# Router logits from split fp16 halves instead of fp32, in a fused gated cross-attention and expert layer

## The chip, the cores and the metric

One core of a Trainium2 chip runs the whole program. The metric is device time in microseconds (us). The kernel before takes 742.02 us, the median of three runs that lie between 740.55 and 746.25 us. The engines are named as in the profile: PE (TensorE; PEld is its weight load), DVE (VectorE), ACT (ScalarE), POOL (GpSimd) and SP (SyncE, which only issues transfers here).

## The reference, cut to what matters

```python
# x: 4 x 1024 tokens of 256; ctx: 4 x 77; 16 heads; 8 experts, 2 per token
x = x + tanh(g_xattn) * cross_attention(layernorm(x), ctx, ctx)   # scores are abs(q.k)/4
xf = layernorm(x)
logits = xf @ w_router                          # 4096 x 256 by 256 x 8
probs = softmax(logits)
topk_w, topk_idx = top_k(probs, 2)
h = gelu(xf @ w1[e] + b1[e])                    # for the two chosen experts of a token
x = x + tanh(g_ffn) * sum_e weight_e * (h @ w2[e] + b2[e])
```

The change concerns the line with `logits` alone. Which two experts a token goes to is read off these logits, so they need more than the precision of one fp16 product.

## The kernel before, in words

The 4096 tokens are worked on in 16 pairs of two 128-row tiles. Stage one (about the first 290 us) is a software pipeline over the pairs. It is written out by hand for every engine as an `even(j)` and an `odd(j)` function; each engine runs its own list in order, and semaphores join them. In one step `even(j)` and `odd(j)` compute the scores of the two tiles of pair j, while pairs j-1 to j-4 are in later phases: softmax and values, output projection, second layer norm, routing. Meanwhile fp32 expert weights stream in and are split into an fp16 high half (ACT, line 776) and a low half (DVE, line 947). Stage two takes tiles of 256 routed rows and runs the expert layers, each product as three fp16 matmuls of halves (lines 1393 and 1415).

The part of a pair j that the change touches runs in `odd(j+3)`. PE turns the 256 normalised rows (`turn_rows`, transposes of line 1337) into one PSUM bank, TURN. ACT copies the bank to `x2_t` in fp32 (`copy_rows`, line 803). PE multiplies it with the 256 x 8 router weights (`router_logits`, line 1370): four fp32 matmuls, which the trace shows as eight with eight weight loads, since each fp32 product appears there as two. DVE copies the 16 logits of a row pair out of the PSUM bank ROUTE (`route(j, 1)`, line 960) and then chooses the two experts (lines 963 to 978).

Two orders matter. In `odd` DVE runs: statistics of the next input, row maxima (line 909), their splitting (915), softmax denominators (922), normalising the values (928), a low half of weights (947), adding the attention to the residual (991), its statistics (935, 941), and last the copy of the logits (960). And before the scores of the next even tile, PE waits in `score_banks_free` for that copy, because the scores overwrite ROUTE:

```python
ready(pe, x2t_sb, j - 3)
ready(pe, x2_sb, min(j - 2, PAIRS - 1))
ready(pe, xt_sb, min(j + 2, PAIRS - 1))
ready(pe, router, j - 3, ROUTER_OPS, 1)     # the copy of line 960
```

The last pairs are routed after the score loop, interleaved by hand with the first two tiles of the expert stage: the logits of pair 14 stand on PE between `turn_tile(1)` and `first_layer(1, second, 0)`, those of pair 15 between `first_layer(1, second, 2)` and `first_layer(1, second, 3)`. The plan of the expert stage (which tile goes to which expert, lines 1205 to 1257) follows on DVE when pair 15 has been placed.

In the trace x2_t is called x_t, the arena holds queries and keys, v_area and prob_t are values and probabilities (later they hold hidden halves and results), and xn_t holds expert rows.

Of the kernel before, what the change touches and what calls it, by code (L numbers as in the profile page):

```python
# [21 lines left out]
F16 = mybir.dt.float16  # L22
# [7 lines left out]
P = 128  # L30
# [4 lines left out]
E = 8  # L35
# [36 lines left out]
W_SCALE = 64.0  # L72

# [86 lines left out]
def setup_phase(nc, t, k):  # L160

    banks = k.banks
    with ExitStack() as ctx:
# [36 lines left out]
        tanh_sb = sem("tanh_sb")  # L200
# [13 lines left out]
        with nc.Block() as block:  # L214
# [107 lines left out]
            def _(dve):  # L322
# [60 lines left out]
                dve.tensor_scalar(k.gated_bo[:], bo_b[:], k.gates[:, 0:1], None, ALU.mult).then_inc(consts, 1)  # L383

# [79 lines left out]
def main_phase(nc, t, k, out, routed):  # L464
# [15 lines left out]
    with ExitStack() as ctx:  # L480
# [12 lines left out]
        x2_t = sb("x2_t", [P, KC, PAIR])  # L493
# [90 lines left out]
        with nc.Block() as block:  # L584
# [162 lines left out]
            def _(act):  # L747
# [40 lines left out]
                def route_exp(j):  # L788
                    ready(act, router, j, ROUTER_OPS, 4)
                    act.activation(l_exp[:], l_shift[:], ACT.Exp).then_inc(router_exp, 1)  # L790
# [9 lines left out]
                def copy_rows(j):  # L800
                    ready(act, x2t_ps, j)
                    ready(act, logit_ps, j - 1)
                    act.activation(x2_t[:].rearrange("p c n -> p (c n)"), TURN, ACT.Copy).then_inc(x2t_sb, 1)
# [94 lines left out]
            def _(dve):  # L898
# [87 lines left out]

                def add_attention(j):
                    x = x_res[:, j % 2]
                    ready(dve, wo_ps, j)
                    ready(dve, res_bo, j)  # L990
                    dve.scalar_tensor_tensor(x.rearrange("p t d -> p (t d)"), PROJ, k.gates[:, 0:1],
                                             x.rearrange("p t d -> p (t d)"), ALU.mult, ALU.add)\
                        .then_inc(x2_sb, 1)
                    ready(dve, x2_sb, j)
                    for tile in range(2):
                        statistics(1, stats2, x, j, tile)
                    aggregate(1, stats2, factors2, j)
# [149 lines left out]
                def odd(j):  # L1147
# [15 lines left out]
                    if token_tile(i - 2):  # L1163
                        normalise_attn(i - 2)
                    if exists(j):
                        low_half(j, 0)
# [17 lines left out]
                low_rows(1)  # L1184
                route(PAIRS - 2, 1)
# [5 lines left out]
                split_hidden(1, 1, 0)  # L1191
                route(PAIRS - 1, 1)
# [69 lines left out]
            def _(pe):  # L1262
                def score_banks_free(i):

                    if i == 0:
                        return
                    ready(pe, prob_abs, min(i, TILES) - 1)
                    j = (i - 1) // 2
                    if i % 2:
                        ready(pe, q_lo_sb, min(j + 1, PAIRS - 1), KC)  # L1270
                        ready(pe, ot_sb, min(j - 2, PAIRS - 1), KC)
                        ready(pe, places, j - 4, PLACE_OPS, 1)
                        if j - 4 == EARLY_PAIRS:
                            ready(pe, early_plan, 0)
                    else:
                        ready(pe, x2t_sb, j - 3)
                        ready(pe, x2_sb, min(j - 2, PAIRS - 1))
                        ready(pe, xt_sb, min(j + 2, PAIRS - 1))
                        ready(pe, router, j - 3, ROUTER_OPS, 1)
# [66 lines left out]
                def turn_attention(j):  # L1346
                    ready(pe, attn_sb, j, 2)
                    ready(pe, x2t_sb, j - 2)
# [16 lines left out]
                def router_logits(j):  # L1365
                    ready(pe, x2t_sb, j)
                    ready(pe, places, j - 1, PLACE_OPS, 1)
                    for tile in range(2):
                        for c in range(KC):
                            mm = pe.matmul(ROUTE[:, tile * E:(tile + 1) * E], x2_t[:, c, tile * P:(tile + 1) * P],  # L1370
                                           k.w_router[:, c], start=(c == 0), stop=(c == KC - 1))
# [143 lines left out]
                pe.wait_ge(x2t_sb, PAIRS)  # L1515
# [14 lines left out]
def gated_cross_attention_and_experts(nc, t, out):  # L1530
    k = Kept()
    with ExitStack() as ctx:
# [29 lines left out]
        with ExitStack() as attn_ctx:  # L1562
# [20 lines left out]
            k.w_router = sba("w_router", [P, KC, E])  # L1583
            k.gated_bo = sba("gated_bo", [P, D])
# [41 lines left out]
```

## Time and profile before

| | before |
|---|---|
| median of 3 runs (range) | 742.02 us (740.55 to 746.25) |
| the profiled execution | 745.57 us, of which the traced span is 743.8 us |
| PE, PEld busy | 692.9 us (93%), 624.9 us (84%) |
| DVE busy | 483.4 us (65%) |
| ACT, POOL busy | 342.8 us (46%), 312.6 us (42%) |
| mean granted TensorE clock | 0.966 of full speed |
| chain that ended last, by engine | PE 57%, DVE 3%, issue 2%, ACT 1%, DMA 1% |

Busy time is an average over stages with different limits. PE's matmuls are pipelined and their ends are modelled, so for PE the distance from one start to the next tells more than the durations. A line of the timeline gives start, length, engine, line, operation, output<-inputs and count; what stands in square brackets is the idle time of that engine just before, and what ended it.

### The profile page before, as it was taken

The page shows a single profiled execution, that of the slowest core. Times are in us where ns is not written, and L with a number is a line of the kernel's source. Part 1 is how long each engine was busy: PE and PEld are TensorE (multiplying, and loading weights), DVE is VectorE, ACT ScalarE, POOL GpSimd, SP SyncE. Part 2 cuts the span into 40 slices and gives each one's busy share as a digit, 9 for nine tenths or more (in the row PEclk, how much of TensorE's full clock was granted, in tenths as well). Part 3 has the DMA queues.
Part 4 walks back from the last instruction along what each step waited for, and adds up shares of the span by engine and source line. Part 5 has one row for each costly group of instructions (what it writes and reads, how often), then busy time and mean ns, then how long its engine had stood idle before and what let it go on. Part 6 is the DMA issues. An engine that isn't in the chain of part 4 may idle for free.

```text
span 743.8 us, 21390 instructions
## 1 busy us (share of the span) xinstructions
PE 692.9 (93%) x6687; PEld 624.9 (84%) x6688; DVE 483.4 (65%) x1246; ACT 342.8 (46%) x702; POOL 312.6 (42%) x423
## 2 busy tenths in 40 slices
PE   4469999999999999889999999999999999999992
PEld 3358999999999998669989989998998998999882
DVE  5345787888787876685655755665665565566551
ACT  1145877777777776533423432432342343233230
POOL 5422357767776554652322332332332233233233
PEclk9658999999999999999999999999999999999997
DMA  3142435454544444226323323222332332333222
GB/s 111 17 134 87 143 122 182 142 172 145 179 152 157 131 159 158 89 59 164 56 46 57 43 46 55 43 50 50 45 55 43 57 43 49 52 43 52 51 29 29
DMA packets 57400, 65.05 MB, mean 87 GB/s; under 512 B 8853, under 2 KB 53054, under 8 KB 57217
## 3 DMA queue, kind: packets, MB, share of 16 engines
q1 hardware_dynamic: 42585, 45.08, 20.2%
q0 software_dynamic: 14656, 19.21, 15.6%
q8 instruction: 34, 0.56, 0.3%
q14 instruction: 21, 0.17, 0.1%
q10 hardware_dynamic: 104, 0.04, 0.0%
HBM read 38.34 MB, written 25.54 MB: 86 GB/s over the span
## 4 chain that ended last, share of the span: by engine, by line
PE 57%; DVE 3%; issue 2%; ACT 1%; DMA 1%; POOL 0%; DVEq 0%; SPq 0%; ACTq 0%; POOLq 0%
PE banks L1393 26%; PE banks L1415 26%; PE banks L1405 2%; PE banks L1329 1%; PE banks L1356 1%; DMA out_dram<-prob_t,meta 1%; DMA x_row<-routed 0%; PE banks L1370 0%; DVE prob L1075 0%; POOL out_dram L725 0%; DVE xn_t L1082 0%; DVE v_area L1077 0%; ACT attn_t L796 0%; ACT prob_t L765 0%; DVE top L909 0%
## 5 line engine op out<-in xcount | busy, mean ns | idle before, releaser
L809 ACT ACTIVATE stage<-banks,bias_t 128x256 f32<-128x256 f32 x312 | 130.5, 470 | 262.6 <-PE banks L1393 262.6
L1393 PE MATMUL banks<-xn_t,w_hi 128*128 128x256 f16 x1248 | 208.5, 274 | 4.8 <-DVE xn_t L1082 4.8
L725 POOL DMA_INDIRECT out_dram<-prob_t,meta x78 | 123.3, 1581 | 194.8 <-DVE prob_t L1097 179.9
L1393 PE MATMUL banks<-xn_t,w_lo 128*128 128x256 f16 x624 | 171.1, 274 | 0.0
L1415 PE MATMUL banks<-w_hi,prob 128*128 x624 | 170.7, 273 | 0.0
L1415 PE MATMUL banks<-w_hi,v_area 128*128 x624 | 170.6, 273 | 0.0
L1415 PE MATMUL banks<-w_lo,prob 128*128 x624 | 170.6, 273 | 0.0
L1393 PEld LDWEIGHTS banks<-xn_t,w_hi 128*128 x1248 | 122.4, 98 | 20.0 <-issue 5.3
L1077 DVE TENSOR_TENSOR v_area<-stage,prob 128x512 f16<-128x512 f32 x156 | 108.2, 693 | 5.4
L1093 DVE SCALAR_TENSOR_TENSOR prob_t<-banks,arena 128x256 f32<-128x256 f32 x78 | 32.9, 421 | 119.1 <-PE banks L1415 118.1
L1075 DVE CAST prob<-stage 128x512 f16<-128x512 f32 x156 | 67.1, 430 | 25.9 <-ACT stage L809 23.2
L705 POOL DMA_INDIRECT routed<-row,pos x64 | 69.3, 1083 | 27.9 <-issue 14.6
L1329 PE MATMUL banks<-v_area,prob_t 128*128 128x34 f32 (+1 forms) x640 | 79.4, 282 | 0.5 <-DVE attn L928 0.3
L1329 PEld LDWEIGHTS banks<-v_area,prob_t 128*128 128x128 f32 x640 | 75.9, 196 | 4.7 <-DVE attn L928 0.7
L1393 PEld LDWEIGHTS banks<-xn_t,w_lo 128*128 x624 | 61.4, 98 | 7.3
L1415 PEld LDWEIGHTS banks<-w_lo,prob 128*128 128x128 f16 x624 | 61.3, 98 | 7.3
L1415 PEld LDWEIGHTS banks<-w_hi,v_area 128*128 128x128 f16 x624 | 61.2, 98 | 7.3
L1415 PEld LDWEIGHTS banks<-w_hi,prob 128*128 128x128 f16 x624 | 61.3, 98 | 6.8
L909 DVE TENSOR_REDUCE top<-prob 128x16 f32<-128x1232 f32 x32 | 45.9, 1435 | 31.7 <-ACT prob L753 31.7
L765 ACT ACTIVATE prob_t<-banks 128x512 f32<-128x512 f32 (+1 forms) x96 | 45.7, 535 | 15.2 <-PE banks L1315 14.9
L1310 PE MATMUL banks<-ident,prob 128*128 128x128 f32 x320 | 52.7, 280 | 0.0
L753 ACT ACTIVATE prob<-banks 128x1232 f32<-128x1232 f32 x32 | 38.8, 1214 | 15.2 <-PE banks L1289 9.2
(200 smaller groups left out, 958.7 us busy)
## 6 DMA issues: line engine op xcount, KB each, us to landing
stage<-in_L_ffn_w_dram SPq DMA_DIRECT2D x32, 512.0 KB, 3.9
x_row<-routed SPq DMA_DIRECT2D x39, 265.0 KB, 2.8
x_in<-in_x_dram SPq DMA_DIRECT2D x16, 256.0 KB, 3.6
x_res<-in_x_dram SPq DMA_DIRECT2D x16, 256.0 KB, 4.0
out_dram<-x_res SPq DMA_DIRECT2D x16, 256.0 KB, 2.7
routed<-pad_rows SPq DMA_DIRECT2D x9, 265.0 KB, 4.0
out_dram<-prob_t,meta POOLq DMA_INDIRECT x78, 3.8
routed<-row,pos POOLq DMA_INDIRECT x64, 2.8
```

The costliest lines, as they stand in the source:

```text
L705: pool.indirect_dma_start(routed[:, :], bass.IndirectOffsetOnAxis(ap=pos[:, held, tile, choice:choice + 1], axis=0), row[:, held, tile], N ...
L725: pool.indirect_dma_start(out[:, :], bass.IndirectOffsetOnAxis(ap=meta[:, pj, b, E:E + 1].bitcast(U32), axis=0), y[:, pj, b], None, comput ...
L753: act.activation(prob[:, i % 2, 0:SCORES].rearrange("p (q n) -> p q n", q=4), S[:, :, 0:QUAD], ACT.Abs)\
L765: act.activation(prob_t[:, first:first + n, :].rearrange("p c n -> p (c n)"), T[:, g, 0:n * P], ACT.Exp, scale=DH ** -0.5).then_inc(pt_sb, 1)
L809: ins = act.activation(hid[:, c], H[:, q, c % PER * SLOTS:(c % PER + 1) * SLOTS], ACT.Gelu_apprx_tanh, bias=k.bias_t[:, bass.ds(e * HC + c ...
L909: dve.tensor_reduce(top_part(i, 0), prob[:, i % 2, 0:SCORES].rearrange("p (h k) -> p h k", k=KEYS), AX.X, ALU.max).then_inc(top_sb, 1)
L1075: dve.tensor_copy(h_hi[:, pj, part], hid[:, part]).then_inc(h_hi_sb, 1)
L1077: dve.tensor_tensor(h_lo[:, pj, part], hid[:, part], h_hi[:, pj, part], ALU.subtract)\
L1310: pe.matmul(T[:, g, c * P:(c + 1) * P], prob[:, i % 2, (first + c) * P:(first + c + 1) * P], k.ident[:], is_transpose=True, start=(c == 0) ...
L1329: mm = pe.matmul(V[:, first * VW:(first + n) * VW], prob_t[:, c, :], k.v_rows[:, b, c, 0:n * VW], start=(c == 0), stop=(c == PCH - 1), ski ...
L1393: mm = pe.matmul(H[:, q, c % PER * SLOTS:(c % PER + 1) * SLOTS], w[:, bass.ds(e, 1), i, c * P:(c + 1) * P].rearrange("p a n -> p (a n)"), ...
L1415: mm = pe.matmul(Y[pj][:, b * D:(b + 1) * D], h[:, pj, c, b * P:(b + 1) * P], w[:, bass.ds(e, 1), c, :].rearrange("p a n -> p (a n)"), sta ...
```

## The change

The router weights are multiplied by 1024 and split once, in the setup, into two fp16 halves `w_router_halves` (two small DVE operations; the exponential's scale takes the 1024 out again). For every pair ACT now writes the turned rows in fp16, `x2_hi`, and DVE forms `x2_lo` = TURN - `x2_hi` in a new function `low_half_rows`, with a semaphore of its own, `x2_lo_sb`. The logits are three fp16 products per tile and 128-row chunk (12 matmuls per pair): high rows by high weights, high rows by low weights, low rows by high weights. Everything on PE that waited for ACT's copy now waits for DVE's subtraction, since DVE too has to have read the bank.

```diff
@@ setup, VectorE
                 dve.tensor_scalar(k.gated_bo[:], bo_b[:], k.gates[:, 0:1], None, ALU.mult).then_inc(consts, 1)
+                dve.wait_ge(ld_wr, 16)
+                dve.tensor_scalar(k.w_router_halves[:, :, 0], k.w_router[:], ROUTER_SCALE, None, ALU.mult)\
+                    .then_inc(router_hi, 1)
+                dve.wait_ge(router_hi, 1)
+                dve.scalar_tensor_tensor(k.w_router_halves[:, :, 1], k.w_router[:], ROUTER_SCALE,
+                                         k.w_router_halves[:, :, 0], ALU.mult, ALU.subtract).then_inc(consts, 1)
@@ main phase
-        x2_t = sb("x2_t", [P, KC, PAIR])
+        x2_hi, x2_lo = (sb(n, [P, KC, PAIR], F16) for n in ("x2_hi", "x2_lo"))
+        x2_lo_sb = sem("x2_lo_sb")
@@ ScalarE
-                    act.activation(l_exp[:], l_shift[:], ACT.Exp).then_inc(router_exp, 1)
+                    act.activation(l_exp[:], l_shift[:], ACT.Exp, scale=1.0 / ROUTER_SCALE).then_inc(router_exp, 1)
...
-                    act.activation(x2_t[:].rearrange("p c n -> p (c n)"), TURN, ACT.Copy).then_inc(x2t_sb, 1)
+                    act.activation(x2_hi[:].rearrange("p c n -> p (c n)"), TURN, ACT.Copy).then_inc(x2t_sb, 1)
@@ VectorE
+                def low_half_rows(j):
+                    ready(dve, x2t_sb, j)
+                    dve.tensor_tensor(x2_lo[:].rearrange("p c n -> p (c n)"), TURN,
+                                      x2_hi[:].rearrange("p c n -> p (c n)"), ALU.subtract).then_inc(x2_lo_sb, 1)
@@ VectorE, odd(j)
                         normalise_attn(i - 2)
+                    if exists(j - 3):
+                        low_half_rows(j - 3)
                     if exists(j):
                         low_half(j, 0)
@@ VectorE, after the score loop
                 low_rows(1)
+                low_half_rows(PAIRS - 2)
                 route(PAIRS - 2, 1)
...
                 split_hidden(1, 1, 0)
+                low_half_rows(PAIRS - 1)
                 route(PAIRS - 1, 1)
@@ TensorE: score_banks_free, turn_attention, router_logits, end of the routing
-                        ready(pe, x2t_sb, j - 3)
+                        ready(pe, x2_lo_sb, j - 3)
...
-                            mm = pe.matmul(ROUTE[:, tile * E:(tile + 1) * E], x2_t[:, c, tile * P:(tile + 1) * P],
-                                           k.w_router[:, c], start=(c == 0), stop=(c == KC - 1))
+                            for n, (half, w) in enumerate(((x2_hi, 0), (x2_hi, 1), (x2_lo, 0))):
+                                mm = pe.matmul(ROUTE[:, tile * E:(tile + 1) * E], half[:, c, tile * P:(tile + 1) * P],
+                                               k.w_router_halves[:, c, w], start=(c == 0 and n == 0),
+                                               stop=(c == KC - 1 and n == 2))
```

On DVE, in the second half of `odd(j)`, the order before is this (line 928 normalises the values, 947 is a low half of weights, 960 the copy of the logits; what an instruction waits for stands behind it):

```order
L915 TENSOR_TENSOR top<-top 128x16 [waits top_sb]
L928 TENSOR_TENSOR attn<-banks,den 128x256 [waits ot_ps,den_sb]
L947 SCALAR_TENSOR_TENSOR w1_lo<-stage,w1_hi 128x1024 [waits w_hi]
L991 SCALAR_TENSOR_TENSOR x_res<-banks,gates,x_res 128x512 [waits res_bo,wo_ps]
L935 BN_STATS stats<-x_res 128x6 [waits stats2,x2_sb]
L935 BN_STATS stats<-x_res 128x6
L941 BN_AGGR mv<-stats 128x2 [waits factors2,stats2]
L941 BN_AGGR mv<-stats 128x2
L960 COPY logits<-banks 128x16 [waits logit_ps]
```

With the change the same stretch reads as follows (the lines are 8 to 13 higher: 936 is the former 928, 968 the former 960):

```order
L923 TENSOR_TENSOR top<-top 128x16 [waits top_sb]
L936 TENSOR_TENSOR attn<-banks,den 128x256 [waits ot_ps,den_sb]
L997 TENSOR_TENSOR x2_lo<-banks,x2_hi 128x512 [waits x2t_sb]
L955 SCALAR_TENSOR_TENSOR w1_lo<-stage,w1_hi 128x1024 [waits w_hi]
L1004 SCALAR_TENSOR_TENSOR x_res<-banks,gates,x_res 128x512 [waits res_bo,wo_ps]
L943 BN_STATS stats<-x_res 128x6 [waits stats2,x2_sb]
L943 BN_STATS stats<-x_res 128x6
L949 BN_AGGR mv<-stats 128x2 [waits factors2,stats2]
L949 BN_AGGR mv<-stats 128x2
L968 COPY logits<-banks 128x16 [waits logit_ps]
```

The subtraction of 512 elements a row stands between the values and the low half of the weights, and six operations up to the copy of the logits now stand behind it.

On PE, the logits of one pair before, and the scores that follow the probabilities' transposes:

```order
L1370 MATMUL banks<-w_router,x2_t 128x8 [waits places,x2t_sb]
L1370 MATMUL banks<-w_router,x2_t 128x8 x3
...
L1289 MATMUL banks<-arena 128x154 [waits xt_sb,router,x2_sb,q_lo_sb,x2t_sb,prob_abs]
L1289 MATMUL banks<-arena 128x154 x23
L1329 MATMUL banks<-v_area,prob_t 128x34 [waits pt_sb,attn_sb]
```

and with the change:

```order
L1388 MATMUL banks<-w_router_halves,x2_hi 128x8 [waits places,x2_lo_sb]
L1388 MATMUL banks<-w_router_halves,x2_hi 128x8
L1388 MATMUL banks<-w_router_halves,x2_lo 128x8
L1388 MATMUL banks<-w_router_halves,x2_hi 128x8 x2
L1388 MATMUL banks<-w_router_halves,x2_lo 128x8
L1388 MATMUL banks<-w_router_halves,x2_hi 128x8 x2
L1388 MATMUL banks<-w_router_halves,x2_lo 128x8
L1388 MATMUL banks<-w_router_halves,x2_hi 128x8 x2
L1388 MATMUL banks<-w_router_halves,x2_lo 128x8
...
L1306 MATMUL banks<-arena 128x154 [waits xt_sb,router,x2_sb,q_lo_sb,x2_lo_sb,prob_abs]
```

Four fp32 matmuls became twelve fp16 ones, and both the first of them and the next scores now wait for x2_lo_sb; the wait for `router` (the copy of the logits) before the scores is unchanged.

## Rows read from the trace of the kernel before

**Rows 1.** The page: PE's busy time, and the granted clock in 40 slices.
```profile
PE 692.9 (93%) x6687; PEld 624.9 (84%) x6688; DVE 483.4 (65%) x1246; ACT 342.8 (46%) x702; POOL 312.6 (42%) x423
PEclk9658999999999999999999999999999999999997
```
**Rows 2.** Timeline of PE and PEld in odd(10): start, length, what.
```profile
194.38 0.58 PE L1289 MATMUL banks<-arena 32*128 32x154 f16 x24
...
199.71 0.97 PEld L1370 LDWEIGHTS banks<-w_router,x_t 128*128 128x128 f32 x8
...
200.52 0.50 PEld L1310 LDWEIGHTS banks<-ident,prob 128*128 128x128 f32 x4
...
202.43 0.58 PE L1289 MATMUL banks<-arena 32*128 32x154 f16 x24
```
**Rows 3.** Timeline of ACT and DVE in the same odd(10).
```profile
197.85 0.60 ACT L803 ACTIVATE x_t<-banks 128x512 f32<-128x512 f32 x1 [0.17 <-PE banks L1337]
...
198.29 0.43 DVE L928 TENSOR_TENSOR attn<-banks,den 128x256 f32<-128x256 f32 x1
...
198.63 1.21 DVE L947 SCALAR_TENSOR_TENSOR w_lo<-stage,w_hi 128x1024 f16<-128x1024 f32 x1
...
201.55 0.14 DVE L960 COPY logits<-banks 128x16 f32<-128x16 f32 x1
```
**Rows 4.** Timeline of DVE and PE in odd(14), where DVE also plans early tiles.
```profile
254.43 0.58 PE L1289 MATMUL banks<-arena 32*128 32x154 f16 x24
...
262.37 0.14 DVE L960 COPY logits<-banks 128x16 f32<-128x16 f32 x1
...
262.76 0.58 PE L1289 MATMUL banks<-arena 32*128 32x154 f16 x24 [0.66 <-DVE logits L960]
```
**Rows 5.** Timeline of PEld, even(10): bf16 products of 8 columns, and what follows.
```profile
190.19 0.10 PEld L1379 LDWEIGHTS banks<-chosen,before 128*128 128x128 bf16 x1
...
190.35 1.59 PEld L1455 LDWEIGHTS banks<-xn_t,x_row 128*128 128x128 f32 x8
```
**Rows 6.** Line 1082: its instructions (ns min/median/max), then one with its successor.
```profile
L1082 DVE TENSOR_TENSOR xn_t<-banks,xn_t x39: 682/684/692, 281.7 to 710.9; 128x512 f16<-128x512 f32 x39
...
297.95 0.69 DVE L1082 TENSOR_TENSOR xn_t<-banks,xn_t 128x512 f16<-128x512 f32 x1 [1.33 <-ACT xn_t L818]
...
298.56 0.17 DVE L960 COPY logits<-banks 128x16 f32<-128x16 f32 x1
```
**Rows 7.** Timeline of DVE: row maxima in even(11), first instruction after the setup.
```profile
204.36 1.44 DVE L909 TENSOR_REDUCE top<-prob 128x16 f32<-128x1232 f32 x1 [1.20 <-ACT prob L753]
...
32.51 0.75 DVE L935 BATCH_NORM_STATS2 stats<-x_in 128x6 f32<-128x256 f32 x2 [5.32 <-PEq L214]
```
**Rows 8.** Timeline of ACT and PEld in odd(16).
```profile
284.06 0.60 ACT L803 ACTIVATE x_t<-banks 128x512 f32<-128x512 f32 x1 [2.41 <-PE banks L1337]
...
285.38 1.07 PEld L1370 LDWEIGHTS banks<-w_router,x_t 128*128 128x128 f32 x8
```
**Rows 9.** Timeline of the routing of pairs 14 and 15, after the score loop.
```profile
297.06 0.97 PEld L1370 LDWEIGHTS banks<-w_router,x_t 128*128 128x128 f32 x8
...
298.78 0.39 PE L1393 MATMUL banks<-xn_t,w_hi 128*128 128x256 f16 x2 [0.66 <-DVE xn_t L1082]
...
304.81 0.60 ACT L803 ACTIVATE x_t<-banks 128x512 f32<-128x512 f32 x1
...
304.89 0.77 DVE L1077 TENSOR_TENSOR v_area<-stage,prob 128x512 f16<-128x512 f32 x1
...
305.46 1.06 PE L1370 MATMUL banks<-w_router,x_t 128*128 128x8 f32 x8 [2.01 <-ACT x_t L803]
```
**Rows 10.** PE's later stall; two windows: length, PE, PEld, DVE, ACT, POOL busy, PEclk, DMA.
```profile
330.54 0.39 PE L1393 MATMUL banks<-xn_t,w_hi 128*128 128x256 f16 x2 [2.70 <-DVE xn_t L1082]
...
290.00:291.00 1.00, 0.04 (x1) 0.04 (x1) 0.65 (x2) 1.00 (x4) 0.54 (x1) 1.00 0.00 0
307.00:311.00 4.00, 4.00 (x24) 3.19 (x23) 2.11 (x12) 2.74 (x5) 3.09 (x4) 0.57 0.46 149
```

More of the change, by code:

```diff
@@ L72 @@
 W_SCALE = 64.0
+ROUTER_SCALE = 1024.0
 def chunk_heads(c):
@@ L199, in setup_phase @@
         v_done, v_sb = sem("v_done"), sem("v_sb")
-        tanh_sb = sem("tanh_sb")
+        tanh_sb, router_hi = sem("tanh_sb"), sem("router_hi")
         spread, key_lo_sb = sem("spread"), sem("key_lo_sb")
@@ L1347, in turn_attention @@
                     ready(pe, attn_sb, j, 2)
-                    ready(pe, x2t_sb, j - 2)
+                    ready(pe, x2_lo_sb, j - 2)
                     turn_pair(TURN, attn, ot_ps)
@@ L1365, in router_logits @@
                 def router_logits(j):
-                    ready(pe, x2t_sb, j)
+                    ready(pe, x2_lo_sb, j)
                     ready(pe, places, j - 1, PLACE_OPS, 1)
@@ L1514, in _ @@
                 pe.matmul(ROUTE[:, 0:E], k.ones[:], k.seen[:], start=True, stop=True).then_inc(count_ps, 1)
-                pe.wait_ge(x2t_sb, PAIRS)
+                pe.wait_ge(x2_lo_sb, PAIRS)
                 tile_pipeline(pe, step, 2)
@@ L1583, in gated_cross_attention_and_experts @@
             k.w_router = sba("w_router", [P, KC, E])
+            k.w_router_halves = sba("w_router_halves", [P, KC, 2, E], F16)
             k.gated_bo = sba("gated_bo", [P, D])
```

## The prediction, made before the changed kernel had run

> **What bounds the kernel now.** I read the page first, then the timeline of one pair in the middle of the score loop, then the loop's end. PE is busy for 93% of the span at full clock nearly throughout [rows 1], so the first guess is that whatever PE saves is saved. The stage has to say whether that holds. Take odd(10) [rows 2]: PE starts the odd tile's scores at 194.38 and the next even tile's at 202.43, 8.05 us later. I made the same reading for odd(4) to odd(13): the distance is 8.04 or 8.05 us in all ten, so one stands for them. In between PE never waits by the profile.
>
> But PE may not start those next scores before DVE has copied the logits out of the bank that they overwrite (the wait for `router` in `score_banks_free`). In odd(10) the copy, line 960, ends at 201.55 + 0.14 = 201.69 [rows 3], 0.74 us before PE starts. How much of that is real slack, another half shows: in odd(14) DVE has extra work and is late, its copy ends at 262.37 + 0.14 = 262.51, and PE, which had been idle for 0.66 us, starts at 262.76 [rows 4]. So from the end of the copy to PE's start at least 0.25 us pass, and the slack in an ordinary odd half is 0.74 - 0.25 = **0.49 us**. That half of odd(14) took 262.76 - 254.43 = 8.33 us: DVE, not PE, set it. The reader should see a second bound that lies half a microsecond under the first.
>
> **The change, part by part.**
>
> Setup: two DVE operations of 16 elements a row behind the last one. DVE's first instruction of the main phase waits 5.32 us for the setup to end [rows 7], so anything below that costs nothing; without that cover two operations like the 0.14 us copy of 16 elements [rows 3] would cost some 0.3 us once.
>
> ACT: the copy of the turned rows writes fp16 instead of fp32, 512 elements from PSUM in both cases. I take the 0.60 us of line 803 [rows 3] as it is. The exponential's scale changes no instruction's size. Nothing.
>
> PE: eight weight loads with their matmuls go. From the first load of line 1370 to the next operation's load 200.52 - 199.71 = 0.81 us pass [rows 2]. Twelve fp16 products of 8 columns come. The nearest rows are the five bf16 products of 8 columns with 128 x 128 weights in lines 1379 to 1383, which take 190.35 - 190.19 = 0.16 us from the first load to the next operation's, 0.032 us each [rows 5]; twelve make 0.38 us. PE saves 0.81 - 0.38 = **0.43 us a pair** and would reach the next scores after 7.62 us.
>
> DVE: one subtraction more per pair, PSUM fp32 and SBUF fp16 to fp16, 128 x 512. Line 1082 is the same shape: 0.684 us in the median. What follows it starts 298.56 - 297.95 = 0.61 us after it [rows 6], since neighbours overlap a little. I take **0.61 us**; the bounds are 0.34 us (line 928, half as many elements, 198.63 - 198.29 [rows 3]) and 0.69. Its place is behind line 928, where its input is ready: ACT's copy ends at 197.85 + 0.60 = 198.45, line 947 could start only at 198.63 [rows 3]. So DVE does not stand still for it. Everything behind it up to the copy of the logits comes 0.61 us later, as nothing there was waiting. PE's logits need the subtraction at 199.71; it would end at 198.63 + 0.69 = 199.32, and the 0.39 us that are left exceed the 0.25 us of the hand-over above.
>
> An ordinary odd half then ends when DVE lets it: 201.69 + 0.61 + 0.25 = 202.55, against 202.43 before and against 202.00 at which PE could go. That is **+0.12 us** a pair, and PE's 0.43 us end as a stall of 0.55 us. The even half is unchanged: DVE's line 909 there still has 1.20 us of idle time before it [rows 7], which shrinks to about 0.7. Odd(3) has an earlier copy and I count it with the ten others: 11 x 0.12 = 1.3 us. In odd(14) DVE already sets the end, so all of the subtraction counts: +0.6 us. Odd(15) lies between 0 and that 0.6; in odd(16) the subtraction ends at the earliest at 284.06 + 0.60 + 0.69 = 285.35, when PE reaches the logits at 285.38 [rows 8], and PE gains up to 0.4 us. The two together I count at nothing, with 0.6 to either side.
>
> After the loop the subtraction is a step of the chain itself. Pair 14: before, PE does the logits at 297.06 while DVE's low half of expert rows (line 1082) is still to come at 297.95, and goes on at 298.78 [rows 9]. Now the subtraction stands behind line 1082 on DVE, and PE's logits behind the subtraction: 298.56 + 0.69 = 299.25, plus the 0.14 us from the end of line 1082 (297.95 + 0.69 = 298.64) to PE at 298.78, plus 0.38 us of products = 299.77. That is +1.0 us, and ACT's GELUs that follow hand it on. Pair 15: before, PE starts the logits as soon as ACT's copy is done (304.81 + 0.60 = 305.41, PE at 305.46) after 2.01 us of idle time. Now DVE has first to finish line 1077 (304.89 + 0.77), then subtract: 304.89 + 0.69 + 0.69 + 0.14 = 306.41, plus 0.38 = 306.79, against 305.46 + 0.81 = 306.27 before, +0.5 us. What comes next, placing pair 15 and the plan, is serial on DVE up to PE's stall of 2.70 us at 330.54 [rows 10], so this stays: **+1.5 us**, with bounds of 0.5 (PE's wait for pair 15 swallows the first delay) and 2.
>
> The clock: the stall of 2.01 us is followed by half clock; the four microseconds from 307 show 0.57 of full speed [rows 10], that is 4 x 0.43 = 1.7 us lost. Two stalls are longer now, one of them new, so one such drop more or one less is possible: 1.7 us to either side, counted at nothing.
>
> Sum: 1.3 + 0.6 + 0 + 1.5 = **+3.4 us** on the profiled execution, 745.57 us with a span of 743.8, which is 3.6 us above the median of the runs shown. I set it on that median: 742.0 + 3.4 = **745.4 us**.
>
> **The rivals.**
>
> *PE's saving counts.* If DVE's copy has more slack than I read (the subtraction adds under 0.49 us, or the hand-over is shorter than 0.25), odd halves get shorter. For it speaks the busy share of PE; at the lower bound of 0.34 us a half would end at 202.28, 0.15 us earlier. In full, PE's 0.43 us in 13 pairs are 5.6 us: 736.4 us. Against it stands odd(14), which shows the hand-over, and line 1082, which shows the price in 39 of 39 instances above 0.68 us. Chance 0.12.
>
> *The clock falls inside the score loop.* Each odd half would now hold a stall of 0.55 us where PE had none. If that is enough for half clock, PE loses 1.7 us or so each time; in each of 13 pairs that makes 22 us, and 764 us. The point from which it decides is the length of the stall: 0.66 us in odd(14) [rows 4] and a window with PE 0.04 busy at 290 [rows 10] left the clock at 1.00, the 2.01 us one did not. The Trainium skill (TensorE: Matmul & The Clock Gate, section on the second failure mode, PSUM-queue cycling) tells of a kernel whose PE idles for moments between groups often enough that the clock keeps going up and down; no row here shows that for short stalls. Chance 0.05.
>
> *DVE becomes late everywhere.* DVE takes 0.69 us without overlap, and its lateness also reaches PE in odd(15) and costs a second clock drop after the loop: 12 x 0.20 + 0.7 + 0.6 + 2 + 1.7 = 7.4 us, 749.4 us. Chance 0.13.
>
> On line 1082's overlap the rows and a rule differ. The Trainium skill (VectorE: DVE Perf Modes, section on the drain that can't be avoided) says that behind a Vector operation the next does not start until the pipe is empty. By it the subtraction would cost 0.69 us and an odd half +0.20 us, 2.4 us in all for twelve of them. The rows show the next start 0.08 us before the end, and I keep 0.61.
>
> **How the numbers follow.** The forecast, a DVE-bound odd half and a slightly longer tail, has a chance of 0.70, with a range of its own from 742 (tail +0.5, clock drop gone, halves unchanged) to 748.5. The rivals above have 0.12, 0.05 and 0.13. The range 740 to 750 holds the forecast, the third rival and part of the first; the rest of the first and the second lie outside. One per cent, 7.4 us, is about what a measurement of this kernel can tell from no change (the three runs lie 5.7 us apart). Faster by that, below 734.6, would need more than all of PE's saving: 0.04. Slower, above 749.4: 0.11. Between: 0.85.
>
> **What the profile will show.** Right: in odd halves 4 to 13 PE starts the even scores 8.1 to 8.25 us after the odd ones, with an idle time of about half a microsecond that the copy of the logits ended, where none stood before; twelve loads in 0.3 to 0.4 us; the subtraction at 0.68 us, next start 0.6 us later; a later start of the first layer behind the logits of pairs 14 and 15. Wrong: odd halves under 8.0 us (DVE had slack), line 947 waiting for ACT's copy, a granted clock below 1.00 between 90 and 280 us, or a span that moved by more than 7 us without any of these.

## The result, and the profile after

The changed kernel takes 754.01 us, the median of ten runs (751.11 to 757.76); the kernel before took 743.71 us in ten runs beside it (740.55 to 746.25). The ratio is 1.0148, 95% interval 1.0123 to 1.0174: slower by 1.5%, with an interval that leaves out no change, and outside the forecast range of 740 to 750 us. The profiled execution took 752.7 us, its span is 750.7 us.

The page answers [rows 1] with these lines:

```profile
PE 688.4 (92%) x6751; PEld 617.3 (82%) x6752; DVE 494.9 (66%) x1264; ACT 342.7 (46%) x702; POOL 311.8 (42%) x423
PEclk9669998999999999999999999999999999999997
```

PE is busy 4.5 us less than before and the span is 6.9 us longer. Of the clock's 40 slices, each 19 us wide, one reads 8 (112.6 to 131.4 us) where all of the loop's read 9 before: a hint, no more. The stage has to be cut finer. First the forecast half, odd(10), in the timeline of ACT, DVE and PE, against [rows 2, 3]:

```profile
199.31 0.60 ACT L811 ACTIVATE x_hi<-banks 128x512 f16<-128x512 f32 x1 [0.17 <-PE banks L1354]
...
200.10 0.68 DVE L997 TENSOR_TENSOR x_lo<-banks,x_hi 128x512 f16<-128x512 f32 x1
...
200.70 1.22 DVE L955 SCALAR_TENSOR_TENSOR w_lo<-stage,w_hi 128x1024 f16<-128x1024 f32 x1
...
201.29 0.19 PE L1388 MATMUL banks<-w_router_halves,x_hi 128*128 128x8 f16 x2
...
201.59 0.63 PE L1327 MATMUL banks<-ident,prob 128*128 128x128 f32 x4
...
203.62 0.14 DVE L968 COPY logits<-banks 128x16 f32<-128x16 f32 x1
...
204.01 0.58 PE L1306 MATMUL banks<-arena 32*128 32x154 f16 x24 [0.56 <-DVE logits L968]
```

Its odd scores start at 195.85, so the half takes 204.01 - 195.85 = 8.16 us. It is what the prediction drew: the subtraction takes 0.68 us and delays what follows by 200.70 - 200.10 = 0.60 us, the copy ends at 203.76, PE follows 0.25 us later after 0.56 us of idle time that stood nowhere in this half before.

Then the even halves, which nothing in the change touches. Windows from the even scores to the next odd scores, of even(5) to (8) and (11) to (13), with length, PE, PEld, DVE, ACT and POOL busy, PEclk, DMA share and GB/s:

```profile
109.96:118.55 8.59, 8.59 (x83) 7.62 (x84) 5.64 (x24) 4.49 (x11) 5.89 (x10) 0.80 0.63 201
126.70:135.35 8.65, 8.65 (x82) 7.57 (x83) 5.81 (x24) 4.48 (x11) 5.60 (x10) 0.80 0.59 187
143.52:150.48 6.96, 6.96 (x82) 6.44 (x84) 5.81 (x24) 4.46 (x11) 5.60 (x10) 1.00 0.53 151
158.65:165.61 6.96, 6.96 (x83) 6.45 (x85) 5.81 (x24) 4.46 (x11) 5.59 (x10) 1.00 0.51 158
204.00:210.98 6.98, 6.97 (x84) 6.46 (x85) 5.83 (x24) 4.48 (x11) 5.61 (x10) 1.00 0.52 147
219.13:227.73 8.60, 8.60 (x83) 7.63 (x84) 5.80 (x24) 4.47 (x11) 5.60 (x10) 0.80 0.58 189
235.97:244.62 8.65, 8.65 (x84) 7.57 (x85) 5.74 (x23) 4.45 (x10) 5.59 (x10) 0.80 0.48 147
```

Before, every even half took 6.96 to 6.98 us. Now even(5), (6), (12) and (13) take 8.59 to 8.65 us at a mean granted clock of 0.80, and the other seven take as long as they did, at 1.00. PE is busy without a gap in both kinds: it does the same work, slower. Inside even(5) the windows and PE's timeline show where:

```profile
109.96 0.58 PE L1306 MATMUL banks<-arena 32*128 32x154 f16 x24 [0.54 <-DVE logits L968]
...
113.00 3.51 PE L1474 MATMUL banks<-xn_t,x_row 128*128 128x256 f32 x8
...
110.00:111.00 1.00, 1.00 (x29) 0.87 (x29) 0.88 (x8) 0.34 (x1) 0.89 (x3) 1.00 0.94 195
111.00:112.00 1.00, 1.00 (x12) 1.00 (x10) 0.29 (x2) 1.00 (x2) 0.92 (x3) 1.00 1.00 360
112.00:113.00 1.00, 1.00 (x14) 1.00 (x14) 1.00 (x1) 0.83 (x2) 0.92 (x2) 0.86 1.02 358
113.00:114.00 1.00, 1.00 (x9) 0.82 (x7) 0.93 (x6) 0.28 (x1) 0.92 (x3) 0.50 0.55 187
114.00:115.00 1.00, 1.00 (x4) 0.82 (x3) 1.00 (x4) 0.00 (x0) 0.89 (x2) 0.50 0.00 0
115.00:116.00 1.00, 1.00 (x4) 0.82 (x3) 0.38 (x1) 0.00 (x0) 1.00 (x2) 0.50 0.00 0
116.00:117.00 1.00, 1.00 (x8) 0.84 (x8) 0.00 (x0) 0.45 (x2) 0.35 (x1) 0.94 0.28 71
```

PE stalls 0.54 us ahead of the scores, goes on at the full level (2.4 GHz), and in the middle of the half the grant falls to 0.50 (1.2 GHz) and comes back. The eight fp32 matmuls of line 1474 take 3.51 us there. One such fall costs a half 8.59 - 6.96 = 1.63 to 8.65 - 6.96 = 1.69 us. In the four halves the grant falls at 112.72, 129.78, 221.94 and 239.01 us, 2.76 to 3.08 us after the half's scores start.

The two profiled executions, cut at PE's starts, then add up so (us):

| stretch | before | after | difference | forecast |
|---|---|---|---|---|
| ahead of odd(3)'s scores | 89.33 | 86.82 | -2.5 | 0 |
| odd(3) to odd(13), eleven halves | 88.52 | 89.69 | +1.2 | +1.3 |
| even(4) to even(14), eleven halves | 76.58 | 83.25 | **+6.7** | 0 |
| odd(14) | 8.33 | 8.94 | +0.6 | +0.6 |
| from there to the first layer behind odd(16) | 23.64 | 23.72 | +0.1 | 0 |
| to the first layer behind pair 14's logits | 12.38 | 13.13 | +0.75 | +1.0 |
| to PE's start after the plan (330.54, 337.50) | 31.76 | 31.95 | +0.2 | +0.5 |
| the expert stage from there | 413.26 | 413.20 | -0.1 | 0 |

(Odd(12) is the longest of the eleven, 8.24 us: its copy ends at 235.64 and PE follows at 235.97, 0.33 us later where odd(10) shows 0.25; no run shows why.) The first row is no effect of the change: five kernels below whose setup is that of the kernel before start odd(3) anywhere from 85.3 to 86.6 us. The mean granted clock over that stretch was 0.81 in the profile before and 0.84 in the one after. The tail is the rows of the routing after the loop, against [rows 9, 10]:

```profile
303.89 0.69 DVE L1095 TENSOR_TENSOR xn_t<-banks,xn_t 128x512 f16<-128x512 f32 x1 [1.25 <-ACT xn_t L826]
...
304.49 0.68 DVE L997 TENSOR_TENSOR x_lo<-banks,x_hi 128x512 f16<-128x512 f32 x1
...
305.23 0.20 PE L1388 MATMUL banks<-w_router_halves,x_hi 128*128 128x8 f16 x2 [2.01 <-DVE x_lo L997]
...
305.55 0.38 PE L1412 MATMUL banks<-xn_t,w_hi 128*128 128x256 f16 x2
...
312.19 0.69 DVE L997 TENSOR_TENSOR x_lo<-banks,x_hi 128x512 f16<-128x512 f32 x1
...
312.94 0.20 PE L1388 MATMUL banks<-w_router_halves,x_hi 128*128 128x8 f16 x2 [2.74 <-DVE x_lo L997]
...
337.50 0.39 PE L1412 MATMUL banks<-xn_t,w_hi 128*128 128x256 f16 x2 [2.78 <-DVE xn_t L1095]
```

One profile is one execution. Each timed run also lists its span and mean granted clock, and (1 - clock) x span is the time that the clock took away, where PE sets the pace. Over the twelve executions on record the clock averages 0.957 (0.953 to 0.962) after; over the 17 executions of the kernel before that stand beside the first experiments it averages 0.968: 32.2 us against 23.4 us lost. The rest of the span is 720.5 against 717.8 us. So of the 11.5 us that the spans differ by, **2.7 us are work on the path, and 8.8 us are clock**; at 1.65 us each that would be about five falls a run, an estimate. Only the difference counts: most of what either kernel loses stands ahead of odd(3), where PE also waits (in the profile before it is busy for 61.68 of those 89.33 us).

### The profile page after: what moved, and what is told of

It reads as the page before. It is cut to its first block, busy times and chain, and to the rows that moved or that the text cites. A ratio compares the mean times of both kernels' runs of the same rounds, so it can differ in the third digit from the quotient of the medians.

```text
span 750.7 us, 21536 instructions
## 1 busy us (share of the span) xinstructions
PE 688.4 (92%) x6751; PEld 617.3 (82%) x6752; DVE 494.9 (66%) x1264; ACT 342.7 (46%) x702; POOL 311.8 (42%) x423
## 4 chain that ended last, share of the span: by engine, by line
PE 56%; DVE 3%; issue 1%; DMA 1%; ACT 1%; POOL 0%; DVEq 0%; SPq 0%; ACTq 0%; POOLq 0%
PE banks L1412 26%; PE banks L1434 26%; PE banks L1424 2%; PE banks L1346 1%; DMA out_dram<-prob_t,meta 1%; PE banks L1373 0%; DVE v_area L1090 0%; DVE prob L1088 0%; DMA x_row<-routed 0%; POOL out_dram L733 0%; DVE xn_t L1095 0%; ACT attn_t L804 0%; ACT prob_t L773 0%; PE banks L1354 0%; DVE prob_t L1106 0%
## 5 line engine op out<-in xcount | busy, mean ns | idle before, releaser
L1346 PE MATMUL banks<-v_area,prob_t 128*128 128x34 f32 (+1 forms) x640 | 77.4, 277 | 1.4 <-DVE best L971 1.0
L1346 PEld LDWEIGHTS banks<-v_area,prob_t 128*128 128x128 f32 x640 | 73.9, 192 | 5.7 <-issue 1.5
L713 POOL DMA_INDIRECT routed<-row,pos x64 | 66.4, 1038 | 27.9 <-issue 14.6
L761 ACT ACTIVATE prob<-banks 128x1232 f32<-128x1232 f32 x32 | 38.8, 1214 | 23.5 <-PE banks L1306 16.6
```

The source lines that it names most:

```text
L713: pool.indirect_dma_start(routed[:, :], bass.IndirectOffsetOnAxis(ap=pos[:, held, tile, choice:choice + 1], axis=0), row[:, held, tile], N ...
L761: act.activation(prob[:, i % 2, 0:SCORES].rearrange("p (q n) -> p q n", q=4), S[:, :, 0:QUAD], ACT.Abs)\
L1346: mm = pe.matmul(V[:, first * VW:(first + n) * VW], prob_t[:, c, :], k.v_rows[:, b, c, 0:n * VW], start=(c == 0), stop=(c == PCH - 1), ski ...
```

## The experiments

The theory (A): the stall of half a microsecond that DVE's late copy leaves on PE in each odd half lets the clock fall in some of the halves that follow; without the stall the loss goes. The rival (B): the new products themselves, twelve of 8 columns in the place of eight wide fp32 weight loads, leave PE too little to do, and the clock falls for that. In all tables below "clock loss" and "rest" are the two parts just explained, as means over the runs.

**Products without the subtraction.** The third product takes the high half of the rows once more, so the logits lack the low half; DVE has no new work, and what waited for the subtraction waits for ACT's copy.

```diff
-                    if exists(j - 3):
-                        low_half_rows(j - 3)
...
-                    ready(pe, x2_lo_sb, j)
+                    ready(pe, x2t_sb, j)
...
-                            for n, (half, w) in enumerate(((x2_hi, 0), (x2_hi, 1), (x2_lo, 0))):
+                            for n, (half, w) in enumerate(((x2_hi, 0), (x2_hi, 1), (x2_hi, 0))):
```

> The twelve fp16 products without the subtraction: the third product takes the high half of the rows a second time (so the low half of the rows is left out of the logits), DVE has no new operation, and PE waits for ACT's copy as before. Theory A (PE's new stall before the even scores, made by DVE's late copy of the logits, is what lets the clock fall): the copy ends 7.31 us after the odd scores, plus 0.25 us of hand-over 7.56, PE is there at 7.62, so no stall; odd halves 7.62 us instead of 8.05, granted clock 1.00 from 90 to 280 us, even halves 6.97 in every pair, and 13 x 0.43 = 5.6 us less than the kernel before: about 738 us. Theory B (the small fp16 products leave PE too little to do, whether or not it stalls): the clock falls to half in some even halves here too, each then 8.6 us, and the time is 738 plus 1.65 for each, 743 to 746 us.

Measured: 735.18 us, seven runs, ratio 0.9909 (0.9874 to 0.9944). Odd(3) to odd(13) take 7.54 to 7.60 us but for one of 7.88 us with a stall of 0.28 us at its end; the even halves take 6.96 to 6.99. The window over the loop:

```profile
90.00:240.00 150.00, 149.72 (x1822) 138.67 (x1822) 127.21 (x433) 116.16 (x216) 110.79 (x175) 1.00 0.50 161
```

All twelve products are there and the clock stays at 1.00: against B. The expert stage lasts 412.7 us where it took 413.3, so the gain doesn't come from tokens that go to other experts. And PE alone needs 7.54 us for an odd half, 0.51 us less than before, not 0.43.

**The stall filled.** Five bf16 matmuls of 224 columns, into a part of a bank that nothing reads, at the end of PE's odd half, where it would wait.

```diff
                         turn_probs(i - 1)
+                    if exists(j - 3):
+                        for _ in range(5):
+                            pe.matmul(V[:, 288:512], k.ident_bf[:], k.spread_top[:, 0:224], start=True, stop=True,
+                                      skip_group_check=True)
```

> The changed kernel with PE kept busy in its stall: behind the transposes of every odd(j) that holds logits stand five more bf16 matmuls of 224 columns, into PSUM columns that nothing reads, about 5 x 0.093 = 0.47 us, in front of the wait for the copy of the logits. All waits and all of DVE's work stay. Theory A: odd halves stay at 8.15 to 8.17 us since DVE sets them, the stall shrinks from 0.55 to under 0.1 us, no even half is longer than 7.0 us, and the time falls by the four to six clock drops of 1.65 us, to 744 to 747 us. Theory B, or any cause other than PE's idle time: drops in the score loop remain, time 751 to 757 us.

Measured: 746.49 us, ratio 1.0046 (1.0027 to 1.0066). PE's timeline in odd(10) and the window over the loop:

```profile
198.71 0.28 PE L1332 MATMUL banks<-top_t,spread_top 128*128 128x128 bf16 x2
198.82 0.64 PE L1504 MATMUL banks<-spread_top,ident_bf 128*128 128x224 bf16 x5
199.55 0.58 PE L1306 MATMUL banks<-arena 32*128 32x154 f16 x24
...
85.00:245.00 160.00, 159.22 (x1913) 146.69 (x1914) 138.58 (x449) 120.34 (x223) 104.95 (x173) 1.00 0.47 154
```

Odd(4) to odd(13) last as long as in the changed kernel (8.15 to 8.18 us, since DVE's copy still sets their end), the products are all there, and the only difference is that PE computes for nothing where it stood still. All even halves take 6.96 to 6.99 us, and over ten runs the clock is 0.969. (The rest is 1.2 us longer than in the changed kernel; the fill also stands in the last odd halves, and what it costs there was not taken apart.) More work on PE makes the program 7.5 us faster. DVE and ACT do here what they do in the changed kernel, so the falls come from PE's idle time and not from another engine's work. Added work would help under B too; against B stand the run above and the stall alone, below.

**The copy of the logits earlier.** On DVE the copy moves ahead of the residual's statistics, so that PE is released before it gets there.

```diff
-                def add_attention(j):
+                def add_attention(j, copied=None):
...
+                    if copied is not None:
+                        route(copied, 1)
                     ready(dve, x2_sb, j)
...
                     if exists(j - 2):
-                        add_attention(j - 2)
-                    if exists(j - 3):
+                        add_attention(j - 2, j - 3 if exists(j - 3) else None)
+                    elif exists(j - 3):
                         route(j - 3, 1)
```

> The changed kernel with the copy of the logits moved on DVE: behind the residual addition and ahead of its statistics, in odd(j) alone. Nothing is left out. The residual addition ends 6.73 us after the odd scores, the copy 6.9, plus 0.25 us of hand-over 7.15, and PE is there at 7.62. Theory A: no stall, odd halves 7.6 us, no clock drop, and against the kernel before 11 x 0.43 saved, some 0.4 in odd(14), 1 us lost behind the loop: about 739 us, faster than both kernels. Theory B: odd halves 7.6 us but some even halves at 8.6: 744 to 748 us.

Measured: 738.89 us, five runs, ratio 0.9946 (0.9926 to 0.9966). DVE and PE in odd(10), whose scores start at 201.77:

```profile
207.75 0.74 DVE L1004 SCALAR_TENSOR_TENSOR x_res<-banks,gates,x_res 128x512 f32<-128x512 f32 x1
208.41 0.16 DVE L968 COPY logits<-banks 128x16 f32<-128x16 f32 x1
208.53 0.75 DVE L943 BATCH_NORM_STATS2 stats<-x_res 128x6 f32<-128x256 f32 x2
...
209.31 0.58 PE L1308 MATMUL banks<-arena 32*128 32x154 f16 x24
```

The copy now ends at 208.57, 0.74 us ahead of PE, and the half takes 7.54 us with no idle time. DVE does all that it did in the changed kernel. The rest of the span falls from 720.5 to 712.3 us and the clock loss from 32.2 to 24.8: both what PE's saving is worth and what the stall took come back by an order of instructions.

**The stall alone.** The kernel before, with no fp16 product, and on DVE in the subtraction's place an operation that nobody reads, long enough (1.12 us) to hold PE up by half a microsecond.

```diff
+                def extra():
+                    dve.tensor_reduce(unused[:], k.spread_top[:, 0:939], AX.X, ALU.max)
...
                         normalise_attn(i - 2)
+                    if exists(j - 3):
+                        extra()
```

> The kernel before, with its fp32 products, and on DVE in the place of the subtraction a reduction over 939 columns of a constant, written to a place that nothing reads; PE has no new wait. It lasts about 1.13 us and moves the copy of the logits by about 1.05 us, to 8.36 us after the odd scores; plus 0.25 us the even scores start at 8.61, where PE could start at 8.05: a stall of 0.55 us as in the changed kernel, but next to fp32 products. Directly that costs 11 x 0.55 plus about 1 us in odd(14), 7 us. Theory A: the clock falls in some of the even halves, 3 to 7 times 1.65 us, in all 755 to 763 us. Theory B: with the fp32 products in place the clock stays at 1.00 through the loop and the time is 750 to 752 us.

Measured: 762.28 us, four runs, ratio 1.025 (1.0205 to 1.0294), mean clock 0.954. Odd(4) to odd(13) take 8.52 to 8.61 us with stalls of 0.41 to 0.50 us; even(5), (11), (12), (13) and (14) take 8.59 to 8.66 us, the others 6.96. PE ahead of even(5), and the windows of even(5), (6) and (11):

```profile
109.46 0.58 PE L1295 MATMUL banks<-arena 32*128 32x154 f16 x24 [0.47 <-DVE logits L961]
...
109.46:118.06 8.60, 8.60 (x84) 7.70 (x85) 5.83 (x24) 4.56 (x11) 5.62 (x10) 0.80 0.57 178
126.65:133.61 6.96, 6.96 (x83) 6.44 (x84) 5.80 (x24) 4.54 (x11) 5.60 (x10) 1.00 0.53 152
204.46:213.12 8.66, 8.66 (x84) 7.55 (x85) 5.89 (x24) 4.62 (x12) 5.61 (x10) 0.80 0.58 174
```

The same falls with the fp32 products in place: the stall is enough, the products are not needed. B is out.

**The delay without PE's saving.** The same with 511 columns, 675 ns, so that DVE is as late as with the subtraction and PE has its old work.

```diff
-                    dve.tensor_reduce(unused[:], k.spread_top[:, 0:939], AX.X, ALU.max)
+                    dve.tensor_reduce(unused[:], k.spread_top[:, 0:511], AX.X, ALU.max)
```

> The kernel before with a DVE operation as long as the subtraction in its place (a reduction over 511 columns of a constant, 0.68 us, its result read by nobody), fp32 products and no new wait on PE. The copy of the logits ends 7.92 us after the odd scores, plus 0.25 us: odd halves of 8.17 us with a stall of only 0.12 us, since PE itself needs 8.05. Theory A (a longer stall is needed for a clock drop): no drop in the loop, time plus 1.2 us in the loop, 0.6 in odd(14), nothing behind the loop: 744 to 745 us. If any stall at all is enough: three to six even halves of 8.6 us, 749 to 755 us.

Measured: 749.78 us, five runs, ratio 1.0093 (1.0061 to 1.0126): more than expected. The rest is 719.1 us, +1.3, about what the halves of 0.11 us more make, but the clock loss is 28.1 us, 4.5 more than in the kernel before beside it. In the profiled run all even halves of the loop are undisturbed (6.96 to 6.99 us) behind odd halves that the late copy lengthens by 0.11 us (PE's recorded idle time there is 0.04 to 0.08 us). One fall stands at the loop's end, behind odd(14), where DVE has extra work: PE's timeline and two windows,

```profile
260.46 0.58 PE L1295 MATMUL banks<-arena 32*128 32x154 f16 x24 [1.25 <-DVE logits L961]
...
262.00:264.00 2.00, 2.00 (x12) 2.00 (x11) 1.57 (x2) 1.34 (x3) 1.04 (x1) 0.50 0.56 195
266.00:268.00 2.00, 2.00 (x15) 1.88 (x14) 1.57 (x6) 1.19 (x3) 0.31 (x2) 0.50 0.07 14
```

which makes the next half 8.39 us where it took 5.19. But this execution is the fastest of the five, at a mean clock of 0.968 as before; of the other four, at 0.958 to 0.963, there is no trace. To find the place of the loss, two runs had the operation in odd(3) to odd(13) alone and in odd(14) alone:

```diff
-                    if exists(j - 3):
+                    if 3 <= j <= 13:
                         extra()
```

> The extra DVE operation (a reduction over 511 columns of a constant, its result read by nobody) in odd(3) to odd(13) alone, beside fp32 products: eleven stalls of 0.12 us, and odd(14) as in the kernel before. If stalls as short as 0.12 us leave the clock alone, and the clock that the run with all thirteen lost went after odd(14)'s stall of 1.25 us, the mean granted clock is that of the kernel before, 0.968, and the time is 743.2 + 1.2 = 744 to 745 us. If the short stalls cost drops of their own, the clock is 0.960 to 0.965 and the time 747 to 750 us.

```diff
-                    if exists(j - 3):
+                    if j == 14:
                         extra()
```

> The same extra DVE operation in odd(14) alone: one stall of about 1.25 us there, no other change in the score loop. If the clock that the run with all thirteen lost went after this one stall, the mean granted clock falls to 0.962 or so in part of the runs, and the time is 743.2 + 0.6 + up to 4 us, 746 to 748 us in the median. If not, 743.5 to 744.5 us at a clock of 0.968.

Measured, ten runs each: 743.59 us (ratio 1.0010, 0.9987 to 1.0033) and 743.15 us (0.9999, 0.9973 to 1.0025). In odd(3) to (13) the delays of 0.11 us cost no clock: the loss is 23.5 us against 23.3 in the kernel before beside it, and the rest +0.8. In odd(14) alone the stall is again 1.25 us and the profiled run's next half 6.78 us instead of 5.19, yet over ten runs the mean clock stays at 0.969. So neither half of that kernel's delay carries its 4.5 us of lost clock; it also had the operation in odd(15) and later, ran on another chip than these two, and has five runs. Where it lost them **stays open**.

**Control: the copy earlier in the kernel before.** The edit of the third experiment, made in the kernel before.

> The kernel before with only the early copy of the logits on DVE (behind the residual addition, ahead of its statistics), no fp16 products. If PE bounds the odd halves there, as read from the trace, they stay at 8.05 us and only odd(14), 8.33 us before, gets shorter by 0.5 us or so: 742 us, no measurable difference. If the copy bounded them too, they would shrink and the time with them, to 740 or less.

Measured: 741.32 us, ratio 0.9972 (0.9948 to 0.9995). Odd halves 4 to 13 stay at 8.04 and 8.05 us: before the change PE itself set them, as read from [rows 2, 3]. Only odd(14) gains, 7.60 us instead of 8.33. So the third experiment's gain is the change's own saving, not something that an earlier copy gives by itself.

**Both mended.** The earlier copy, and after the loop the subtraction of pair 14 ahead of the low half of expert rows.

```diff
-                low_rows(1)
                 low_half_rows(PAIRS - 2)
+                low_rows(1)
                 route(PAIRS - 2, 1)
```

> The kernel with the early copy of the logits, and behind the loop one line of DVE's list exchanged: the subtraction for pair 14 stands ahead of the low half of expert rows (low_rows(1)) instead of behind it, since ACT's copy for it is done 1.4 us before that one can start. Nothing is left out. PE then has the logits of pair 14 done before it may start first_layer(1, second, 0), and its stall of 2.01 us there splits into about 0.5 and 0.8: it goes on about 0.85 us earlier. If the tail is the serial chain that I take it for, all of it reaches the end: 738.0 us, 0.9 under the early copy alone. If pair 15's chain through ACT swallows it: 738.9 us.

Measured: 736.51 us, six runs (734.72 to 739.49), ratio 0.9916 (0.9886 to 0.9947). PE's wait ahead of the logits of pair 14 falls to 0.70 us, where the kernel with only the earlier copy still shows 2.01 (first row):

```profile
289.50 0.20 PE L1390 MATMUL banks<-w_router_halves,x_hi 128*128 128x8 f16 x2 [2.01 <-DVE x_lo L997]
```
```profile
287.66 0.69 DVE L997 TENSOR_TENSOR x_lo<-banks,x_hi 128x512 f16<-128x512 f32 x1 [0.42 <-ACT x_hi L811]
...
288.41 0.21 PE L1390 MATMUL banks<-w_router_halves,x_hi 128*128 128x8 f16 x2 [0.70 <-DVE x_lo L997]
```

It beats both kernels; of its gain over the earlier copy alone (1.1 us in the rest) the two intervals don't let one be sure.

| kernel | median us | ratio to before | mean clock | clock loss | rest |
|---|---|---|---|---|---|
| before | 742.4 to 743.7 | 1 | 0.968 | 23.4 | 717.8 |
| after | 754.01 | 1.0148 | 0.957 | 32.2 | 720.5 |
| products without the subtraction | 735.18 | 0.9909 | 0.968 | 23.3 | 710.9 |
| the stall filled | 746.49 | 1.0046 | 0.969 | 22.8 | 721.7 |
| the copy earlier | 738.89 | 0.9946 | 0.966 | 24.8 | 712.3 |
| before + 1.12 us on DVE | 762.28 | 1.0250 | 0.954 | 35.2 | 724.8 |
| before + 0.675 us on DVE | 749.78 | 1.0093 | 0.962 | 28.1 | 719.1 |
| the same, odd(3) to (13) | 743.59 | 1.0010 | 0.968 | 23.5 | 718.8 |
| the same, odd(14) | 743.15 | 0.9999 | 0.969 | 23.3 | 717.7 |
| before, the copy earlier | 741.32 | 0.9972 | 0.971 | 21.7 | 717.5 |
| both mended | 736.51 | 0.9916 | 0.968 | 23.5 | 711.2 |

## Why the prediction was wrong

*What bounds an odd half: right.* The second bound under PE's, the slack of 0.49 us and the hand-over of 0.25 us held: from odd(4) to odd(13) halves of 8.14 to 8.17 us against 8.17 forecast, but for odd(12) with 8.24. The subtraction costs 0.60 us against 0.61 (median 0.681 us long). The section of the Trainium skill that the prediction set against its row (VectorE: DVE Perf Modes, "The DRAIN you can't avoid") adds that a next operation which is not held starts earlier, so page and row need not differ. Odd(3), which has an earlier copy, stayed at 8.04 us; odd(14) grew by 0.6 as forecast. That the stalls, 0.54 to 0.56 us but for 0.44 ahead of even(4) and 0.64 ahead of even(13), meet the forecast 0.55 is in part luck: PE could go 8.16 - 7.54 = 0.62 us earlier, and its recorded idle time is some 0.07 us less than that, as where the copy lengthens a half by 0.11 us and 0.04 us of idle time are recorded.

*PE's saving: under-sized.* 0.43 us was forecast, 0.51 measured; PE's natural odd half is 7.54 us, not 7.62. The twelve products take 201.59 - 201.29 = 0.30 us by their starts, 0.025 each, not 0.032. The forecast read [rows 5], starts of weight loads; the matmuls' own starts in that same place of the kernel before,

```profile
190.25 0.17 PE L1379 MATMUL banks<-chosen,before 128*128 128x8 bf16 x1
...
190.37 0.46 PE L1455 MATMUL banks<-xn_t,x_row 128*128 128x256 f32 x1
```

give 0.12 us for five, 0.024 each. The Trainium skill (TensorE: Matmul & The Clock Gate, "Back-to-back issue gap") has a floor of about 25 ns between matmuls of up to 64 columns. Row and rule agree. The size of the saving did not matter to the time, because DVE held the half.

*The tail: over-sized.* +1.5 forecast, 0.75 + 0.2 = 0.95 measured, inside the bounds. For pair 14 PE starts 305.23 - (304.49 + 0.68) = 0.06 us after the subtraction, where 0.14 was taken, and goes on 0.32 us after its first product, where 0.38 was taken; the same two pieces are short in pair 15.

*The work on the path as a whole: +3.4 forecast, +2.7 measured over the runs.* Had the clock held, the median would have been about 754.0 - 8.8 = 745.2 us and inside the range. The run with the filled stall shows the case: 746.49 us.

*The step that failed: the clock.* The prediction counted it at nothing with one drop to either side, and gave the clock falling inside the loop a chance of 0.05. Its reason was a deciding point, the length of the stall, read off two single events: 0.66 us in odd(14) [rows 4] and a window of 1 us with PE 0.04 busy [rows 10] had left the clock at 1.00. But these were single stalls, behind a loop without any. The change puts 0.55 us into every pair, and four of eleven halves fall in the profile, about five by the estimate for the mean run: 8.8 us where 0 were counted. The price per fall was read right (1.7 us forecast from [rows 10], 1.63 to 1.69 measured); the number of falls was not. The length of a stall doesn't decide alone: 0.54 us ahead of even(5) and 0.55 ahead of even(6) and (12) were followed by a fall, 0.55 to 0.56 ahead of even(7) to (11) and (14) by none, nor was 1.00 us ahead of even(15) (grant 1.00 from 268.70 to 273.88). Which of equal stalls is followed by one stays open.

The second rival's mechanism is thus what happened, at four or five pairs instead of thirteen: 754.0 us lies between the forecast's 745.4 and the rival's 764. The Trainium skill (TensorE: Matmul & The Clock Gate, "A second HAM failure mode: psum-queue depth-cycling") tells of a kernel in which short idle moments between groups of matmuls, coming often, make the clock go up and down between its two levels, so that throughput is lost although a matmul at the upper level is as fast as ever. This case's traces agree: the waits of 0.41 to 0.56 us at a PSUM bank that is reused in each pair, halves at a mean of 0.80 beside halves at 1.00. The prediction had that sentence and set single stalls against it; a row that shows one stall says nothing on stalls that return.

*The test that the prediction itself named was the right one:* a granted clock below 1.00 between 90 and 280 us. It reads 0.96 over 86 to 252 us after and 1.00 before:

```profile
86.00:252.00 166.00, 160.51 (x1853) 146.95 (x1852) 138.20 (x444) 119.61 (x223) 104.84 (x172) 0.96 0.45 147
```
```profile
89.00:247.00 158.00, 158.00 (x1801) 147.02 (x1799) 131.22 (x437) 118.85 (x220) 108.45 (x171) 1.00 0.48 155
```

## What to carry to other kernels

Where a change takes work off the engine that sets the pace and puts some on the one just under it, look for the instruction that releases the first engine and move that ahead of whatever needn't precede it: here a copy of 0.14 us behind 1 us of statistics decided between 754.0 and 738.9 us. A short stall that returns in every round of a loop on TensorE is not worth its length alone: price it at some chance of a clock fall each time (here 0.55 us of stall in a pair, and 8.8 us of lost clock in a run), and read the granted clock in windows of half a round, since the page's slices hide it. If such a stall can't be removed, filling it with matmuls for nothing can pay: it brought 7.5 us here.

## What had not been expected of the hardware

- Stalls of 0.41 to 0.56 us, once in 15 us on a TensorE otherwise busy without a gap, are enough for falls from the full to the half level; each costs 1.63 to 1.69 us. Delays of 0.11 us in the same place, eleven of them, cost none (mean clock 0.968 over ten runs).
- The fall comes late: in even(5) the stall ends at 109.96 and the grant is still 1.00 from 110 to 112, then 0.50 from 113 to 116, while PE is busy throughout; in the four halves it comes 2.76 to 3.08 us after the stall's end. Whoever looks for the cause just ahead of the slow matmuls finds nothing there.
- Equal stalls differ: of two of 0.55 us in one execution, that ahead of even(6) is followed by a fall, that ahead of even(9) by none.
